# GpSimd convolves one chunk, the x product is taken chunk by chunk, and the gate's first projection and Silu come later

## The edit

Chunk 2 of direction 1 is convolved by GpSimd: ScalarE copies the projection from PSUM to the first third of flow3, and GpSimd does all four taps from there, with the second third as scratch, ahead of its split of B and C. VectorE skips that chunk. The x product waits for one chunk's Silu at a time. The gate's projection of chunk 0 moves from before the x product to the end of PRELUDE, and its Silu to unit 1 of the loop, after the Silus of direction 1. With the new order the x product has bank 4, the dt jobs banks 5 to 7 and the gate's projection bank 0; TensorE's wait ahead of the first sum (unit 1) covers the last job of PRELUDE, as before. The spreads of unit 0 are issued between the two first lazy projections. The semaphore late_conv is new; its declaration is left out here.

```diff
@@ PRELUDE @@
 
 
 Y_BANK, B_BANK, C_BANK, IN_BANK = (0, 6), 2, 3, 4
-PRELUDE = ([("u", d, c) for d in range(2) for c in range(CH)] + [("z", 0, 0), ("xd", 0, 0)] + [("dt", 0, c) for c in range(CH)])
+PRELUDE = ([("u", d, c) for d in range(2) for c in range(CH)] + [("xd", 0, 0)] + [("dt", 0, c) for c in range(CH)] + [("z", 0, 0)])
 
 READERS = {"u": "v", "z": "a", "xd": "v", "dt": "av"}
+BY_POOL = ("u", 1, CH - 1)
 
 LAZY = ([("z", 0, 1), ("z", 0, 2), ("xd", 1, 0)] + [("dt", 1, c) for c in range(CH)] + [("z", 1, c) for c in range(CH)])
 LAZY_BANK = 6
@@ -509,7 +510,7 @@
             return (job(*what) + 6) % 8
 
         def freed(j, engine):
-            return sum(engine in READERS[kind] for kind, _, _ in PRELUDE[:j + 1])
+            return sum(engine in ("a" if what == BY_POOL else READERS[what[0]]) for what in PRELUDE[:j + 1])
 
         def chunk(tile, c):
             return tile[:, c * T:(c + 1) * T]
@@ -629,8 +630,8 @@
                             at = (2 * d + part) * 2 * DI + col
                             last = nc.tensor.matmul(out, mem.in_wT[:, at:at + 128], mem.hT[:, part, :], start=part == 0, stop=part == 1)
                     elif kind == "xd":
-                        pe.wait_ge(silu_done, (d + 1) * CH)
                         for k in range(CH):
+                            pe.wait_ge(silu_done, d * CH + k + 1)
                             at = (d * CH + k) * XD
                             last = nc.tensor.matmul(out[0:XD], mem.xproj_wT[:, at:at + XD], chunk(mem.u[d], k), start=k == 0, stop=k == CH - 1)
                     else:
@@ -777,12 +778,12 @@
                     project(j)
 
                 for c in range(2):
-                    pe.wait_ge(act_freed, freed(job("dt", 0, c), "a"))
-                    pe.wait_ge(ve_freed, freed(job("dt", 0, c), "v"))
+                    pe.wait_ge(act_freed, freed(job("dt", 0, c + 1), "a"))
+                    pe.wait_ge(ve_freed, freed(job("dt", 0, c + 1), "v"))
                     project_lazy(c)
-
-                spread_b(0)
-                spread_c(0)
+                    if c == 0:
+                        spread_b(0)
+                        spread_c(0)
                 outputs = 0
                 for u in range(UNITS - 1):
                     if u + 1 < WHOLE_UNITS:
@@ -837,7 +838,10 @@
                                          scale=mem.conv_w[:, (d * CH + c) * 4 + 3:(d * CH + c) * 4 + 4]).then_inc(conv_started, 1)
 
                 def silu_channel(d, c):
-                    act.wait_ge(conv_done, d * CH + c + 1)
+                    if ("u", d, c) == BY_POOL:
+                        act.wait_ge(late_conv, 1)
+                    else:
+                        act.wait_ge(conv_done, d * CH + c + 1)
                     nc.scalar.activation(chunk(mem.u[d], c), chunk(mem.u[d], c), ACT.Silu).then_inc(silu_done, 1)
 
                 def silu_gate(d, c):
@@ -971,9 +975,9 @@
                 silu_channel(0, 0)
                 start_conv(1, 1)
                 silu_channel(0, 1)
+                act.wait_ge(made, job(*BY_POOL) + 1)
+                nc.scalar.activation(mem.raw, bank(mem, job_bank(*BY_POOL), T), ACT.Copy).then_inc(act_freed, 1)
                 silu_channel(0, 2)
-                start_conv(1, 2)
-                silu_gate(0, 0)
                 act.preload_act_table(ACT.Exp)
                 keep_xd(0)
                 for c in range(CH):
@@ -993,6 +997,7 @@
                         keep_c(2)
                         for c in range(CH):
                             silu_channel(1, c)
+                        silu_gate(0, 0)
                         silu_gate(0, 1)
                         silu_gate(0, 2)
                         act.preload_act_table(ACT.Exp)
@@ -1055,6 +1060,22 @@
                         wait_c(pool, three(u)[0])
                         nc.gpsimd.tensor_tensor(flow(u), flow(u), c_rows(three(u)[0]), ALU.mult).then_inc(z_made, 1)
 
+                def late_taps():
+
+                    pool.wait_ge(act_freed, 1)
+                    tile, raw = images(chunk(mem.u[1], CH - 1)), images(mem.raw)
+                    at = 2 * CH - 1
+                    chain.settle(pool, nc.gpsimd.tensor_scalar(tile, raw, mem.conv_w[:, 4 * at + 3:4 * at + 4], mem.conv_b[:, at:at + 1], ALU.mult, ALU.add))
+                    for k in range(1, 4):
+                        at = (2 * CH - 1) * 4 + 3 - k
+                        chain.settle(pool, nc.gpsimd.tensor_scalar(images(mem.scaled)[:, :, k:M], raw[:, :, k:M], mem.conv_w[:, at:at + 1], None, ALU.mult))
+                        step = nc.gpsimd.tensor_tensor(tile[:, :, 0:M - k], tile[:, :, 0:M - k], images(mem.scaled)[:, :, k:M], ALU.add)
+                        if k < 3:
+                            chain.settle(pool, step)
+                        else:
+                            step.then_inc(late_conv, 1)
+                    pool.wait_ge(late_conv, 1)
+
                 def lower_parts(d):
 
                     rest = (mem.xd[0], mem.xd_rest)[d]
@@ -1065,6 +1086,7 @@
 
                 for k in range(DECAYS):
                     nc.gpsimd.memset(images(mem.decay[k])[:, :, 0:1], 0.0).then_inc(zeroed, 1)
+                late_taps()
                 pool.wait_ge(zeroed, DECAYS)
                 pool.wait_ge(ve_freed, freed(job("xd", 0, 0), "v"))
                 lower_parts(0)
@@ -1107,6 +1129,8 @@
 
                     tap_at = [0] * CH
                     for c, k in ((0, 1), (0, 2), (1, 1), (0, 3), (1, 2), (2, 1), (1, 3), (2, 2), (2, 3)):
+                        if ("u", d, c) == BY_POOL:
+                            continue
                         if k == 1:
                             ve.wait_ge(conv_started, d * CH + c + 1)
                         else:
@@ -1758,6 +1782,7 @@
         for x, n in (("u", 2), ("decay", DECAYS), ("flow", FLOWS), ("dt", 2), ("dtu", 2), ("gate", 2), ("f_size", 2), ("c_row", C_ROWS), ("split", 2)):
             buffers[x] = [buffers[f"{x}{i}"] for i in range(n)]
         buffers["last_c"] = buffers["flow3"]
+        buffers["raw"], buffers["scaled"] = buffers["flow3"][:, 0:T], buffers["flow3"][:, T:2 * T]
         buffers["gated"] = buffers["gate"]
         mixer.close()
         late = stack.enter_context(nc.sbuf_tensor("late_slots", [128, LATE * PAIR_COLS], F32))[:]
```

More of the change, by code:

```diff
@@ L495, in mixer_stage @@
          b_made, row_made, row_kept, decayed, in_made, scanned, z_made, last_z_made, third_z_made, y_added, y_whole, zeroed, gate1_ready, gated, out_made,
-         ve_chain, rest_made, c_saved, turn_made, turn_kept, diag_ready, spread_in_made) = semaphores(
+         ve_chain, rest_made, c_saved, late_conv, turn_made, turn_kept, diag_ready, spread_in_made) = semaphores(
             nc, stack, " ".join("m_" + x for x in (
@@ L500, in mixer_stage @@
                 "b_made row_made row_kept decayed in_made scanned z_made last_z third_z y_added y_whole zeroed gate1 gated out_made "
-                "ve_chain rest c_saved turn_made turn_kept diag spread_in").split()))
+                "ve_chain rest c_saved late_conv turn_made turn_kept diag spread_in").split()))
         c_loaded = semaphores(nc, stack, "m_c_loaded0 m_c_loaded1 m_c_loaded2")
```

## The computation

```python
h = _L0_tok_ref(x, tok_w, tok_b)                  # patches to 192 channels, fake-quantised
h = _layernorm(h + _L0_attn_ref(h, ...))          # Mamba in two directions
h = _layernorm(h + _L0_ffn_ref(h, ...))           # 64 soft experts

def _mamba(h, in_w, conv_w, conv_b, xproj_w, dt_w, dt_b, A_log, D, out_w):
    u, z = jnp.split(h @ in_w.T, 2, axis=-1)      # 384 channels each
    u_c = jax.lax.conv_general_dilated(jnp.swapaxes(u, 1, 2), k, (1,), [(3, 0)], feature_group_count=384)
    u = jax.nn.silu(jnp.swapaxes(u_c, 1, 2) + conv_b)
    dt, Bm, Cm = jnp.split(u @ xproj_w.T, [12, 28], axis=-1)
    dt = jax.nn.softplus(dt @ dt_w.T + dt_b)
    A = -jnp.exp(A_log)
    def step(hst, inp):
        dA = jnp.exp(dt_t[:, :, None] * A)
        hst = hst * dA + (dt_t * u_t)[:, :, None] * B_t[:, None, :]
        return (hst, jnp.einsum('bdn,bn->bd', hst, C_t))
    _, ys = jax.lax.scan(step, h0, xs)
    y = (jnp.swapaxes(ys, 0, 1) + u * D) * jax.nn.silu(z)
    return y @ out_w.T
# the attention: forward on h, backward on h[:, ::-1], joined and projected, added to x
```

## Where the time went without the edit

| what | value |
|---|---|
| time, median of 3 | 362.59 us |
| profiled execution, its own time | 362.48 us |
| span of its slowest core (core 4) | 360.6 us |
| spans of the eight cores | 355.6 to 360.6 us |
| PE busy | 307.7 us, 85% |
| DVE busy | 198.4 us, 55% |
| ACT busy | 128.8 us, 36% |
| POOL busy | 86.0 us, 24% |
| chain that ended last | DMA 20%, PE 18% |

### Its profile

How to read it: one execution, slowest core, us unless ns; L and a number is a source line. 1 busy time by engine, 2 the same in 40 slices (tenths; PEclk the granted TensorE clock), 3 DMA queues, 4 the chain that set the end, 5 groups by cost and what they waited for, 6 DMA issues and landing times. The chain is left out here.

```text
span 360.6 us, 6361 instructions; the slowest of 8 cores (355.6 to 360.6 us)
## 1 busy us (share of the span) xinstructions
PE 307.7 (85%) x2571; PEld 191.0 (53%) x2571; DVE 198.4 (55%) x315; ACT 128.8 (36%) x301; POOL 86.0 (24%) x70
## 2 busy tenths in 40 slices
PE   1799999957887988999989999999999949679992
PEld 1674578633433546878777254454444425546561
DVE  4999966899999999989755111221112111010113
ACT  1111154789999779897133200000100000000013
POOL 1000023025789986666511000000000000000000
PEclk9999999955999999999998799999999969999999
DMA  7999500999999272541239699999999999999970
GB/s 189 322 328 230 131 2 9 293 308 341 331 352 329 81 238 49 125 155 49 84 97 298 225 298 318 345 338 337 342 346 342 333 356 337 316 321 337 349 279 25
DMA packets 13077, 89.13 MB, mean 247 GB/s; under 512 B 1708, under 2 KB 2476, under 8 KB 4664
## 3 DMA queue, kind: packets, MB, share of 16 engines
q1 hardware_dynamic: 12892, 88.62, 76.8%
q10 hardware_dynamic: 156, 0.11, 0.1%
HBM read 88.49 MB, written 0.24 MB: 246 GB/s over the span
## 5 line engine op out<-in xcount | busy, mean ns | idle before, releaser
L1189 DVE TENSOR_TENSOR_SCAN flow<-decay,psum 128x864 f32<-128x864 f32 x32 | 62.2, 1951 | 2.1 <-PE psum L707 1.1
L1633 ACT ACTIVATE mix_flat<-psum 128x192 f32<-128x192 f32 x16 | 5.3, 330 | 138.4 <-PE psum L1573 138.4
L1677 DVE TENSOR_TENSOR mix_flat<-psum,owner 128x288 f32<-128x288 f32 x16 | 7.3, 457 | 75.4 <-PE psum L1581 75.4
L932 ACT ACTIVATE decay<-first_late,a_neg 128x280 f32<-128x280 f32 x96 | 43.5, 520 | 10.4 <-DVE flow L1189 6.9
L1052 POOL TENSOR_TENSOR flow<-flow,c_rows 128x864 f32<-128x864 f32 x17 | 34.3, 2019 | 14.3 <-DVE flow L1189 12.9
L716 PE MATMUL psum<-flow,ident 128*128 128x432 f32 x68 | 31.2, 584 | 4.3 <-POOL flow L1052 4.2
L1278 PE MATMUL psum<-early_slots,xs_flat 128*16 128x384 f32 x252 | 33.7, 520 | 0.2 <-DMA middle_slot<-in_experts 0.2
L1659 DVE COPY rows<-psum 128x384 f32<-128x384 f32 x16 | 8.9, 558 | 42.9 <-PE psum L1278 37.2
L1581 PE MATMUL psum<-mix_flat 128*72 128x192 f32 x128 | 24.3, 334 | 7.2 <-ACT mix_flat L1633 7.2
L1573 PE MATMUL psum<-early_slots,rows 128*32 128x192 f32 x504 | 25.8, 328 | 4.9 <-DMA early_slots<-in_experts 4.9
L741 PE MATMUL psum<-flow,ident 128*128 128x288 f32 (+1 forms) x120 | 25.5, 356 | 0.1
(11 more groups left out here) (243 smaller groups left out, 492.1 us busy)
## 6 DMA issues: line engine op xcount, KB each, us to landing
early_slots<-in_experts SPq DMA_DIRECT2D x42, 1152.0 KB, 29.5
late_slots<-in_experts SPq DMA_DIRECT2D x11, 1152.0 KB, 24.2
middle_slot<-in_experts SPq DMA_DIRECT2D x6, 1152.0 KB, 28.7
early_slots<-in_x_rest SPq DMA_DIRECT2D x3, 1512.0 KB, 19.1
w_slot<-in_experts SPq DMA_DIRECT2D x2, 1152.0 KB, 36.4
late_slots<-in_experts SPq DMA_DIRECT2D x2, 768.0 KB, 35.8
early_slots<-in_x_rest SPq DMA_DIRECT2D x2, 756.0 KB, 18.7
pack<-in_pack SPq DMA_DIRECT2D x1, 1201.5 KB
```

The source lines that it names most:

```text
L932: last = nc.scalar.activation(images(chunk(mem.decay[u % DECAYS], k))[:, :, live], images(chunk(mem.dt[d], c))[:, :, live], ACT.Exp, scale ...
L1189: nc.vector.tensor_tensor_scan(tile[:, order], mem.decay[u % DECAYS][:, order], in_psum(u)[:, order], 0.0, ALU.mult, ALU.add).then_inc(sca ...
```

## Timing with the edit

Slower: a run takes 0.65% more time than it did.

| | before | with the change |
|---|---|---|
| time, median of 8 runs each | 362.89 us | 365.32 us |
| ratio, 95% interval | | 1.0065 (1.0034 to 1.0095) |
| profiled execution, its own time | 362.48 us | 365.19 us |
| span of its slowest core | 360.6 us | 363.4 us (core 3) |

A forecast was written before the change was run, and what follows sets the result against it. VectorE, starting a scan state about every 3.08 us, was taken to bound the kernel around the change; -0.75 us (prelude), about +2.4 (stall) and +0.4 (clock) gave about +2.1 us, so 364.7 us, range 361.8 to 367.5.

The forecast's parts named there:

- the first sum of y would start about 2.8 us later: In the scan loop: the first sum waits until ScalarE empties bank 0, at 87.8 instead of 84.97.
- a stall of 2.4 us: Ahead of state 3: its B row follows the late sum; 0.45 us is hidden and about 2.4 us stall VectorE.
- a shift of the scan loop: At the kernel's end: the experts' last weight slots free only after the mixer, so a shift arrives nearly whole.
- ScalarE's chain: In the prelude: Silu, table load, keeping the x product, sizes and exponential set the first scan, not VectorE's taps.
- the prelude 0.75 us: Ahead of the loop: two operations leave ScalarE's chain, the x product finishes earlier, first scan about 0.75 us sooner.
- GpSimd's convolution ends in time: In the prelude: GpSimd's seven operations take about 5 us and end in time for the split.
- 0.4 us for TensorE's clock: In the loop: the sum runs at half clock and may stay there longer, adding 0.4 us.
- The prediction's way to the other side: In the loop: the later sum is caught up at full clock, only the shorter prelude counts, about 361.8 us.

## Afterwards

### Why the prediction was right, and where it was wrong

In the loop VectorE runs one scan after another, one for each state, counted from 0; the prelude is what stands ahead of scan 0. The main cause of the slowdown is a PSUM bank. With the gate's projection at the end of the prelude it lies in bank 0, where y of direction 0 is summed. TensorE's first sum waits until ScalarE has done the gate's Silu, now behind three other Silus in unit 1, and the B row of state 3 stands behind that sum. VectorE, which sets the pace there, stands idle for 2.53 us; scan 3 follows scan 2 by 5.58 us instead of 3.08, on every core to 0.01 us. When only the bank was freed early, by a 0.41 us copy, the kernel took 360.67 us, the same as the kernel before on that chip (ratio 1.0002). When only the gate was moved in the kernel before, it took 362.86 us (1.0071), as slow as with the whole change (1.0065).

Point by point:

- The prediction said that the first sum of y would start about 2.8 us later and that 0.45 of it was hidden, which leaves a stall of 2.4 us. Right: from the first scan on, the first sum starts 2.81 us later (7.05 us after it, against 4.24), the stall grew from nothing to 2.53 us, and scan 3 is 2.50 us later than its rhythm.
- It said that a shift of the scan loop reaches the end nearly whole, as the last slots' loads start when the mixer is over. Right on the slowest cores: 186.4 us from the last scan to the end before, 186.3 after.
- It said that ScalarE's chain, not VectorE's taps, sets the first scan. Wrong: VectorE was the last, by 0.16 us. Before, ScalarE's exponential ended at 74.00 and VectorE, busy without a gap with its taps and sizes, came to the step that needs both at 74.16. In the changed kernel with the three taps back on VectorE, the exponential was done at 72.85 but VectorE went on only at 73.37, and the first scan was no earlier than before. The taps had to leave VectorE for anything to be won.
- It gave the prelude 0.75 us and took it that GpSimd's convolution ends in time for its split of B and C. Wrong, and this is the term that was mis-sized. ScalarE did keep the x product 0.78 us earlier (8.22 us after the prelude's start, against 9.00), and VectorE's step behind the exponential came 0.96 us earlier (11.92 us after the start, against 12.88), but the first scan is only 0.2 us earlier, on two cores not at all. GpSimd's seven operations took 6.5 us, not 5, and then the split took 79.09 - 75.27 = 3.82 us, where it had taken 75.34 - 73.10 = 2.24. VectorE waited 0.62 us for it, where its gap there had been 0.10, and its two steps beside it took 0.10 us longer each. With the bank freed early and the taps put behind the split the first scan came at 19.01 to 19.22 us, against 19.45 before.
- It added 0.4 us for TensorE's clock, which might stay low longer. It did: in a stretch of 4 us around the start of state 3 the granted clock was 0.50 (1.2 GHz) with the change, and before it was 0.71 on average, as it rose to 2.4 GHz in that stretch. In the windows of both (start:end, us, busy us of each engine, granted clock, DMA):

```profile
core 4: us, PE busy (x) PEld busy (x) DVE busy (x) ACT busy (x) POOL busy (x), PEclk, DMA share, GB/s
...
88.10:92.10 4.00, 3.69 (x11) 1.88 (x10) 3.90 (x4) 3.99 (x8) 2.10 (x2) 0.71 1.01 341
```

```profile
core 3: us, PE busy (x) PEld busy (x) DVE busy (x) ACT busy (x) POOL busy (x), PEclk, DMA share, GB/s
...
88.90:92.90 4.00, 4.00 (x8) 1.82 (x7) 1.47 (x2) 3.87 (x9) 2.00 (x1) 0.50 1.00 329
```

  But nothing waited for it: state 4's B row was made at 94.50 and used at 95.04, straight behind scan 3. The term was nothing.
- A gain that it didn't have: with VectorE late, two later waits for B rows shrink from 0.44 + 0.23 to 0.18 + 0.24 us on the slowest core, 0.25 us back. On the other cores they are 0 to 0.70 us together.

The sum by the traces of the slowest cores, at the start of scan 7 and from the prelude's start: -0.20 (prelude) + 2.50 (stall) - 0.25 (later waits) = +2.05 us, (105.75 - 62.06) - (102.92 - 61.28). The forecast had -0.75 + 2.4 + 0.4 = +2.1. Its total was near by luck, because two errors cancelled: 0.55 us too much gain in the prelude, and 0.55 us too much loss in the loop (0.4 for the clock and 0.25 given back, less 0.1 by which the stall was longer). On the eight cores the loss at this scan is 1.7 to 2.3 us. The interval of the ratio is 1.2 to 3.4 us and holds this sum.

The prediction's way to the other side, that the later sum is caught up, didn't happen: the B row stands behind the sum in TensorE's program, so the delay can't be made up after it has reached VectorE.

### What to carry to other kernels

When a job moves in a list that also hands out PSUM banks, look at who uses its new bank next, and how long the old content stays: a move that is free for its engine can hold a bank that the critical loop is about to write. If the late work only needs the data, a short copy to SBUF in idle time frees the bank. Before taking work off one of two engines that reach a meeting point within 0.2 us of each other, count on gaining only when both get shorter.

### What the runs showed of the hardware that was not expected

- GpSimd and VectorE slow one another in the prelude. GpSimd's two casts of the split (32x288) took 0.41 and 0.42 us before, beside VectorE's sizes out of PSUM, and 1.13 and 1.14 us with the change, beside VectorE's steps whose operands are all in SBUF; those steps went from 1.06 to 1.16 us. The ends of the rows say what GpSimd waited for, the end of VectorE's step: in the changed kernel the casts ended at 76.40 and 77.60, each 0.29 us after the VectorE step that had begun before it (ended at 76.11 and 77.31), and the subtraction behind them at 79.09, 0.59 us after the step that ended at 78.50. In the kernel before, the same subtraction took 1.26 us and ended 0.59 us after VectorE's step that ended at 74.75. So the split goes at the pace of VectorE's steps, one for one. With the taps after the split one of GpSimd's tensor-scalar operations took 1.66 us, where it takes 0.99 with the taps ahead of it, and VectorE's step 1.43 instead of 1.06. The Trainium skill, "SBUF — State Buffer", section "Who interferes with whom", says that a VectorE instruction with two SBUF inputs contends with a GpSimd instruction that reads SBUF. The traces agree for such pairs, and not only they suffer: the subtraction in the kernel before was held beside a VectorE step with one SBUF input. GpSimd lost most (0.7 us of 1.13), VectorE a tenth of a microsecond, or up to 0.37.
- ScalarE copies what GpSimd convolves from PSUM to SBUF first, in 0.41 us. The Trainium skill, "GPSIMD Engine Reference", section "Engine selection", says that GpSimd has no PSUM port; the kernel's copy to flow3 fits that, and no run here tried it without the copy.
- TensorE's granted clock rose late when its work came late: it was 0.50 until 90 us and 1.00 from 91 us before, 0.50 until 93 us and 1.00 from 94 us with the change. TensorE had stood idle for 3.2 us ahead of the first sum, waiting for the gate's Silu, but the clock was at half before that sum in both kernels, and its four products took 3.25 us, as they had before (3.22).
